# The second half of a projection's ternary weights, made on GpSimd in place of ScalarE and VectorE

### What is the reference?

```python
def ternarize_weights(w):
    gamma = jnp.mean(jnp.abs(w))
    return jnp.sign(jnp.round(w / (gamma + EPS))) * gamma

def bitlinear(x, w):
    xn = layer_norm(x)
    x_hat = xn + jax.lax.stop_gradient(absmax_quant(xn) - xn)
    w_hat = w + jax.lax.stop_gradient(ternarize_weights(w) - w)
    return jnp.einsum('bsd,od->bso', x_hat, w_hat)

h = bitlinear(x, w_fc)                   # 512 tokens x 256 -> 1024
h = jax.nn.gelu(h, approximate=False)
return bitlinear(h, w_proj)              # 1024 -> 256
```

### What does the change do?

GpSimd makes blocks 4 to 7 of the ternary weights in three instructions of 128x1024 elements: a comparison `w > t`, a comparison `-w > t`, and their difference, all with float16 results. They stand in GpSimd's program ahead of `ffn_scale(0)` and start once the raw weights have landed and the threshold is known. The sign on ScalarE and the product on VectorE are taken out, and TensorE waits for GpSimd's semaphore in their place. The results of the comparisons lie in the space of the signs that are no longer made, and in a buffer that the usual path leaves unused.

```diff
+        past = sb("past", [P, 3, LEN])
+        w_over = w_proj_sign[:, PAIRS:, :]
+        w_under = past[:, 0, :].bitcast(f16).rearrange("p (a b) -> p a b", a=PAIRS)
...
@@ gpsimd
             norm(0)
             norm(1)
+
+            rows = slice(PAIRS, KG)
+            pool.wait_ge(l_proj, 16)
+            pool.wait_ge(s_thr2, 1)
+            nc.gpsimd.tensor_scalar(w_over, w_proj_raw[:, rows, :], proj_s[:, 1:2], None, ALU.is_gt).then_inc(s_compared, 1)
+            nc.gpsimd.tensor_scalar(w_under, w_proj_raw[:, rows, :], -1.0, proj_s[:, 1:2], ALU.mult, ALU.is_gt).then_inc(s_compared, 1)
+            pool.wait_ge(s_compared, 2)
+            nc.gpsimd.tensor_tensor(w_proj_tern[:, rows, 0:DM], w_over, w_under, ALU.subtract).then_inc(s_tern_pool, 1)
 
             ffn_scale(0)
@@ scalar
             top(0, 2)
-            proj_sign(1)
             gelu(0, 3)
@@ vector
             hidden(0, 0)
             hidden(0, 1)
-            proj_ternary(1)
             hidden(0, 2)
@@ tensor, project(r, j)
                 if r == 0:
-                    pe.wait_ge(s_tern_proj, 1 + j // 2)
+                    pe.wait_ge((s_tern_proj, s_tern_pool)[j // 2], 1)
@@ tensor, column sums
             for b in range(KG):
-                pe.wait_ge(s_tern_proj, 1 + b // PAIRS)
+                pe.wait_ge((s_tern_proj, s_tern_pool)[b // PAIRS], 1)
```

More of the change, by code:

```diff
@@ L112, in macaron_kernel @@
         g = sb("g", [P, 3, 2 * HALF])
-        past = sb("past", [P, 3, LEN])
         diag_sb, gram_out, g_sq = sb("diag_sb", [P, 2 * GT]), sb("gram_out", [P, 2, HT, 2 * GT]), sb("g_sq", [P, 2, HT])
@@ L182, in macaron_kernel @@
             sem("s_sdt"), sem("s_diag"), sem("s_eT"), sem("s_eTc"), sem("s_hopT"))
-        s_mean = sem("s_mean")
+        s_mean, s_compared, s_tern_pool = sem("s_mean"), sem("s_compared"), sem("s_tern_pool")
         s_product, s_added = sem("s_product"), sem("s_added")
```

### What did one profiled run look like?

The page is one execution under the profiler, slowest core; times in us unless marked ns, Lnnn a source line. Parts: engine busy times, 40 slices in busy tenths (PEclk is TensorE's granted clock), DMA queues, the critical chain, the costliest instruction groups (busy, mean ns, idle before and its releaser), DMA issues. The chain is left out here.

```text
span 112.1 us, 2121 instructions; the slowest of 8 cores (111.2 to 112.1 us)
## 1 busy us (share of the span) xinstructions
PE 96.7 (86%) x769; PEld 61.7 (55%) x769; DVE 83.1 (74%) x213; ACT 64.4 (57%) x124; POOL 31.2 (28%) x46
## 2 busy tenths in 40 slices
PE   5996899799987959999989999998998989999500
PEld 2351577478754847864453362566458856886300
DVE  0578889677979696999968679979658368179760
ACT  4407899975952766879976734233324982685000
POOL 2140000002032270028498948531800220002020
PEclk9999999999999999999999999999999999999995
DMA  3989998000000000000000000000000000000202
GB/s 85 275 237 302 306 311 294 27 0 3 9 0 0 0 6 0 0 0 0 0 0 0 0 0 0 0 0 3 9 0 0 0 6 0 0 0 6 102 7 95
DMA packets 1166, 5.84 MB, mean 52 GB/s; under 512 B 128, under 2 KB 128, under 8 KB 640
## 3 DMA queue, kind: packets, MB, share of 16 engines
q1 hardware_dynamic: 1152, 5.66, 17.0%
HBM read 5.13 MB, written 0.52 MB: 50 GB/s over the span
## 5 line engine op out<-in xcount | busy, mean ns | idle before, releaser
L642 DVE SCALAR_TENSOR_TENSOR gates<-g,fc_s,gates 128x512 f16<-128x512 f32 x16 | 11.7, 747 | 5.9 <-ACT gates L393 5.9
L1021 PE MATMUL ps_a<-xhi,w_fc_tern 128*128 128x256 f16 x56 | 12.8, 273 | 1.0 <-DVE xlo L636 0.6
L383 ACT ACTIVATE g<-ps_a,fc_s 128x512 f32<-128x512 f32 x14 | 9.4, 677 | 6.5 <-PE ps_a L1023 6.5
L1023 PE MATMUL ps_a<-xlo,w_fc_tern 128*128 128x256 f16 x56 | 12.8, 272 | 0.0
L281 POOL TENSOR_TENSOR g_rstd<-g_eps,neg_half 128x2 f32<-128x2 f32 x4 | 2.8, 690 | 35.3 <-DVE g_eps L667 35.3
L393 ACT ACTIVATE gates<-g,fc_s 128x512 f16<-128x512 f32 x16 | 11.4, 720 | 0.4
L1067 PE MATMUL ps_q<-ones_f 128*128 128x512 f16 x27 | 9.3, 504 | 1.8 <-POOL w_proj_tern L270 1.3
L276 POOL TENSOR_TENSOR xrstd<-xvar,neg_half 128x2 f32<-128x2 f32 x6 | 4.7, 783 | 15.0 <-DVE xvar L617 15.0
L1055 PE MATMUL ps_p<-w_proj_tern,gates 128*128 128x257 f16 x64 | 8.5, 275 | 0.0
L1055 PE MATMUL ps_q<-w_proj_tern,gates 128*128 128x257 f16 x64 | 8.5, 275 | 0.0
L1257 PE MATMUL ps_c<-tail_sb,ygT 128*128 128x256 f32 x32 | 7.9, 391 | 0.0
(11 more groups left out here) (192 smaller groups left out, 225.7 us busy)
## 6 DMA issues: line engine op xcount, KB each, us to landing
w_in_raw<-in_w_in SPq DMA_DIRECT2D x1, 1344.0 KB, 15.3
tail_sb<-in_tail SPq DMA_DIRECT2D x1, 1042.0 KB, 18.0
w_fc_raw<-in_w_fc SPq DMA_DIRECT2D x1, 1024.0 KB, 8.3
w_proj_raw<-in_w_proj SPq DMA_DIRECT2D x1, 1024.0 KB, 11.5
out<-x SPq DMA_DIRECT2D x2, 256.0 KB, 2.7
front_sb<-in_front SPq DMA_DIRECT2D x1, 320.0 KB, 3.2
front_sb<-in_front SPq DMA_DIRECT2D x1, 256.0 KB, 3.3
```

Source lines behind the costliest of these rows:

```text
L383: nc.scalar.activation(g[:, i % 3, :], hidden_bank(r, j), ACT.Gelu, scale=fc_scale).then_inc(s_gelu, 1)
L642: nc.vector.scalar_tensor_tensor(pair_view(glo, r, j), halves(g[:, i % 3, :]), g_scale, pair_view(ghi, r, j), ALU.mult, ALU.subtract).then ...
L1021: nc.tensor.matmul(bank[:, b * HALF:(b + 1) * HALF], w_fc_tern[:, k, cols], xhi[STAGE[u]][:, k, tok], start=(k == 0), stop=False)
L1023: last = nc.tensor.matmul(bank[:, b * HALF:(b + 1) * HALF], w_fc_tern[:, k, cols], xlo[STAGE[u]][:, k, tok], start=False, stop=(k == KX - 1))
```

### How long did it take before?

| | us |
|---|---|
| time, median of 3 runs | 114.43 (114.28 to 114.70) |
| the profiled execution, its own time | 113.91 |
| its span, slowest core | 112.1 (cores 111.2 to 112.1) |
| busy: TensorE matmul | 96.7 (86%) |
| busy: VectorE | 83.1 (74%) |
| busy: ScalarE | 64.4 (57%) |
| busy: GpSimd | 31.2 (28%) |

### What did the forecast say?

The first FFN's feed of TensorE was taken as the bound: a 1.0 us gain without collisions, a 2.6 us loss fully serialised; with part overlapping, a 1.7 us loss, so 116.1 us, between 113.6 and 117.3.

### What happened to the run time?

The kernel now needs 5.9% more time.

The changed kernel takes 121.24 us (median of 4, 120.79 to 121.64), the kernel before 114.39 us beside it: a ratio of 1.059, 95% interval 1.055 to 1.064, or 6.85 us slower. The profiled execution has a span of 119.0 us, against 112.1. In the later comparisons the kernel before ran between 114.07 and 117.15 us, because in some executions of every kernel the granted clock of some cores falls in the middle of the program (to between 0.81 and 0.86, from 50 to 70 us, where a profile shows it) and they take 2 to 3 us longer; so the experiments are compared by one stretch of the trace first, and by the time only where an execution or a core is undisturbed by that fall.

The account below looks back on a forecast made before the run.

Parts of the forecast that it names:

- VectorE and GpSimd holding each other up: First FFN's weights: the engines exclude each other on two-input SBUF work; 2.6 us loss fully serialised, 1.7 with part overlapping.
- the price of GpSimd's work: GpSimd's three instructions: 1.25 us per comparison, 2.5 us for the difference, 5.0 us together, from 16.9 to about 21.9 us.
- The engine that would be last: VectorE, before TensorE's third projection pair: serialised with GpSimd, its third low part ends at 25.25 us against about 22.6.
- the row that the forecast rested on: Profile row: a two-input VectorE instruction begun while GpSimd worked took 1.69 us where its fellows take about 0.69.
- That nothing gives the loss back: After the first FFN's delayed low parts: VectorE's later work follows in order, so the 2.6 us serialised loss stays.
- The gain without collisions: TensorE's third projection pair: runs on about 1.0 us earlier if GpSimd finishes by about 21.6 us; faster by over 0.5%: 0.2.

Follow-up runs that it names:

- the run with the repeats: Changed kernel plus four unused GpSimd instructions behind the difference: both comparisons again, a product with the threshold, a comparison with a constant; 129.03 us, one execution.

### Why was the prediction wrong?

116.1 us were forecast, a loss of 1.7, and 6.85 were measured, four times as much. The direction came out, but not for the reason given: the forecast loss was to come from VectorE and GpSimd holding each other up, and that by itself costs 0.6 us.

**The main cause** is that GpSimd's three instructions take 9.8 us (3.90 + 3.71 + 2.12), so that the second half of the weights comes at 27.09 us, and TensorE, which could go on at 22.6, idles 4.50 us for it; after the idling its granted clock is 0.50, which adds 1.4 to 2.6 us by core. With GpSimd's share cut to two blocks the wait is 0.27 us and the stretch from the threshold to the first FFN's last additions is back at 18.5 us (18.7 before, 24.7 in the changed kernel). On cores 4 to 7, the least disturbed by a later fall of the clock, that kernel and the one before both take 112.3 us. With the second comparison written as one operation, 0.86 us shorter, TensorE's wait fell by 0.87 us.

**The step that failed: the price of GpSimd's work.** The forecast had no row for a large one-input instruction there and scaled a two-input one, 1.27 us for 512 elements, by elements read: 1.25 us for each comparison, 2.5 for the difference, 5.0 together. Alone, the comparisons take 2.85 us with one operation and 3.71 with two, the difference 2.12. These are 8.7 us in place of 5.0, and beside VectorE's work 9.8. The difference was priced nearly right; one-input work on float32 was not cheaper by reading half as much but dearer. By elements written, the same row would have given 2.5 us for each of the three, 7.6 together. The Trainium skill (GPSIMD Engine Reference, 4.1 Engine selection) calls one-input elementwise work on GpSimd "roughly line-rate", which would be about 0.9 us for 1,024 elements at one in each cycle of the 1.2 GHz that the page gives, an estimate from that page; the trace does not agree, 2.77 to 3.71 us.

**The engine that would be last: wrong.** The forecast loss came from VectorE: its low parts and GpSimd's instructions were laid end to end, so that the third low part ended at 25.25 us. It ended at 21.3, and VectorE, after three more low parts, idled 4.88 us. The two engines do hold each other up, as predicted, but for a part of an instruction: the first comparison was 1.05 us longer than alone, the first and the fourth low part took 1.48 and 1.28 us where 0.70 is usual, and the second and third ran at full speed with a comparison under way. In the row that the forecast rested on, the two-input GpSimd instruction was only 1.27 us long and VectorE's came free about 1.1 us after its start, so a part could not be told from the whole there. The same GpSimd work with nobody waiting for it lengthened the stretch by 0.6 us, a tenth of the loss. The Trainium skill (SBUF — State Buffer, SBUF: two separate sides and Who interferes with whom) has a GpSimd read and a VectorE instruction with two SBUF inputs contend for one read interface, the first to start holding it for the whole instruction. That they contend, the trace shows; that GpSimd's instruction holds it to its end, the trace contradicts: the second and third low part took 0.70 us each while a comparison of 3.90 us was under way.

**What TensorE does after a long wait: missing.** The forecast moved TensorE's work later at an unchanged speed. On the slowest core, after the wait the granted clock was 0.50 (1.2 GHz) until about 32 us, eight products took 1.90 us in place of 1.06, and the third pair's start to the first FFN's last additions took 15.28 us in place of 12.92: 2.36 us on top of the 4.2 of lateness. With 20 unused matmuls in the wait the clock stayed at 1.00, those 15.28 us were 12.94, and the stretch was 1.4 to 2.6 us shorter by core. At the end of the program the gain is seen less surely: that kernel took 118.93 us in the one execution whose clock did not fall again later, and 121.3 to 122.0 us in seven with a lower mean clock on some cores (0.81 between 60 and 70 us in the two profiles), which the kernel before has in some executions too.

**That nothing gives the loss back: right.** From the first FFN's last additions to the end, the cores take 76.0 to 76.6 us in both kernels.

**The gain without collisions,** 1.0 us: not seen. It needed the weights by 21.6 us, and at 8.7 us of GpSimd's own work they could not have come before about 25.7 even with VectorE out of the way (17.0 + 8.7). With two blocks on GpSimd the third pair did start earlier, 5.2 us behind the threshold in place of 6.0, but the fourth then waited 0.27 us, and the stretch was only 0.2 us shorter than before.

### What carries over to other kernels?

Before work goes to an idle engine, time one instruction of just that form and size there, or take the dearest neighbouring row as the price: scaling by elements read was off by a factor of 2.3 to 3 for the comparisons here, and by elements written it would have been nearer (2.5 us against 2.85, 3.71 and 2.12). Idle time of the receiving engine is no measure of room; what counts is when its result is needed, here 5.4 us after it begins (17.28 to 22.64 us), against 9.8 us of work. And a wait of TensorE after which its clock is down costs more than its length: 4.50 us of waiting brought another 1.4 to 2.6.

### What did the hardware show that was not expected?

- On GpSimd a one-input instruction of 128x1024, float32 to float16, takes 2.8 us whether it compares or multiplies, and 3.7 us with a second operation; a two-input difference of the same size on float16 takes only 2.1.
- GpSimd holds VectorE up for a part of its instruction only. In the run with the repeats, a VectorE instruction of 128x2 elements with one SBUF input, 0.17 us in the kernel before, took 0.98 us right after a comparison had begun:

```profile
30.41 0.98 DVE L679 TENSOR_SCALAR g_sq<-g_sq 128x2 f32<-128x2 f32 x1
```

  The comparison had begun at 30.27 us. Taken back from its end by its usual 0.17 us, the small instruction was let go at about 31.2, some 0.95 us into a comparison of 3.71. The low parts held up in the changed kernel fit the same length: with 0.70 us for the work itself, the fourth was let go 0.96 us after the second comparison's start (22.13 against 21.17). Why it is this long was not tested.
